# Time mixing: carries and keep argument on ScalarE instead of VectorE, with a new periodic order of all engines

### What is the reference?

```python
shifted = pad(x[:, :-1])                       # x of the step before
r, k, v = mix(x, shifted, time_mix_*) @ W_*.T  # three products
w, u = -exp(time_decay), time_first
def step((a, bst), (kt, vt)):                  # along the sequence, per channel
    wk = kt + u
    p = max(bst, wk)
    e1, e2 = exp(bst - p), exp(wk - p)
    out = (e1 * a + e2 * vt) / (e1 + e2 + EPS)
    ww = bst + w
    p2 = max(ww, kt)
    e1b, e2b = exp(ww - p2), exp(kt - p2)
    return (e1b * a + e2b * vt, p2 + log(e1b + e2b + EPS)), out
x2 = x + group_norm(sigmoid(r) * wkv) @ W_o.T
out = x2 + ffn(layernorm(x2))
```

### What was edited?

The carries of peak, log mass and accumulator, and the keep argument, are made by ScalarE instead of VectorE. The keep argument is now the Relu of the negated value, and the exponential takes scale -1 in turn. At the first block of a sequence the carry copies from two small constant tiles, where VectorE used a memset. The order inside `period` is changed on all engines: among other things the load of x tile 2 comes behind tiles 0 and 3, the input statistics are spread out, `gap` of the second pair is moved to the end of the period and `accumulate` of group 0 to the beginning of the next, and the sigmoids stand in two groups, each followed by a preload of the table with logarithm and exponential.

```diff
 # SyncE, period
                 load_x(s + 1, 1)
-                load_x(s + 1, 2)
                 load_x(s + 1, 0)
                 load_x(s + 1, 3)
                 load_residual(q - 1, 0)
                 store(q - 1, 0)
+                load_x(s + 1, 2)
 ...
 # ScalarE
+            def peak_carry(s, p):
+                if not mixes(s):
+                    return
+                if s > 0:
+                    act.wait_ge(peak_made, (s - 1) * C + 2 * p + 2)
+                    act.wait_ge(gap_made, (s - 1) * PAIRS + p + 1)
+                    act.wait_ge(add_arg, (s - 1) * C + 2 * p + 2)
+                    act.wait_ge(share_made, (s - 1) * C + 2 * p + 2)
+                    act.wait_ge(keep_arg, (s - 1) * C + 2 * p + 2)
+                before = lowest[:] if s % NB == 0 else G[:, pair(p), T:T + 1]
+                f(G[:, pair(p), 0:1], before, ACT.Copy).then_inc(peak_in, 1)
+
+            def log_carry(s, p):
 ...
+                f(L[:, pair(p), 0:1], before, ACT.Copy).then_inc(logm_in, 1)
+
+            def acc_carry(s, p):
 ...
+                f(A[:, pair(p), 0:1], before, ACT.Copy).then_inc(acc_in, 1)
+
+            def keep_argument(s, g):
+                act.wait_ge(gap_made, s * PAIRS + g // 2 + 1)
+                if g == 0:
+                    act.wait_ge(mass_made, (s + 1) * C)
+                elif g == 2:
+                    act.wait_ge(acc_made, s * C + 2)
+                f(E_ps[:, g % 2, :], G[:, g, 0:T], ACT.Relu, bias=neg_decay[:, g:g + 1], scale=-1.0).then_inc(keep_arg, 1)
+
             def keep(s, p):
-                f(E_ps[:], E_ps[:], ACT.Exp).then_inc(keep_made, 1)
+                f(E_ps[:], E_ps[:], ACT.Exp, scale=-1.0).then_inc(keep_made, 1)
 ...
 # ScalarE, period (old order)
-                sigmoid_r(s - 1, 2)
-                share(s - 1, 0)
-                y_high(q - 1, 3)
-                share(s - 1, 1)
                 share(s - 1, 2)
                 share(s - 1, 3)
-                sigmoid_r(s - 1, 3)
                 if mixes(s - 1):
                     act.preload_act_table_set(LOG_EXP)
 ...
 # ScalarE, period (new order, the stretch of the sigmoids)
                 sigmoid_r(s - 1, 0)
                 sigmoid_r(s - 1, 1)
+                mix_high(s, KIND_K, 1)
+                y_high(q - 1, 3)
+                log_carry(s, 0)
+                share(s - 1, 0)
+                share(s - 1, 1)
+                if mixes(s - 1):
+                    act.preload_act_table_set(LOG_EXP)
+                log_carry(s, 1)
+                x_log(s + 1, 0)
                 sigmoid_r(s - 1, 2)
+                sigmoid_r(s - 1, 3)
+                mix_high(s, KIND_K, 2)
                 share(s - 1, 2)
                 share(s - 1, 3)
                 if mixes(s - 1):
                     act.preload_act_table_set(LOG_EXP)
+                x_rstd(s + 1, 0)
+                peak_carry(s, 0)
 ...
 # VectorE
-            def peak_carry(s, p):
-                    v.memset(G[:, pair(p), 0:1], LOWEST).then_inc(peak_in, 1)
-                    v.tensor_copy(G[:, pair(p), 0:1], G[:, pair(p), T:T + 1]).then_inc(peak_in, 1)
-            def keep_argument(s, g):
-                v.tensor_scalar(E_ps[:, g % 2, :], G[:, g, 0:T], decay[:, g:g + 1], 0.0,
-                                ALU.add, ALU.min).then_inc(keep_arg, 1)
 ...
 # VectorE, period (new order, its beginning and end)
+                accumulate(s - 1, 0)
                 accumulate(s - 1, 1)
                 past_minus_v(s - 1, 0)
                 x_stats(s + 1, 0)
+                residual(q - 1, 0)
+                add_v(s - 1, 1)
                 mix(s, KIND_K, 0)
                 mix(s, KIND_K, 1)
 ...
                 keep_shift(s + 1)
                 add_v(s, 0)
+                head_variance(s - 1)
                 head_affine(s - 1)
-                accumulate(s, 0)
+                gap(s, 1)
```

More of the change, by code:

```diff
@@ L50, in time_mixing @@
         ln_eps = sb("ln_eps", [P, 1])
+        lowest = sb("lowest", [P, 2, 1])
+        zero = sb("zero", [P, 2, 1])
         mixc = sb("mixc", [P, 3, C])
@@ L198, in period @@
                 store(q - 1, 0)
+                load_x(s + 1, 2)
                 load_residual(q - 1, 1)
                 store(q - 1, 1)
-                load_residual(q - 1, 3)
                 load_residual(q - 1, 2)
                 store(q - 1, 2)
+                load_residual(q - 1, 3)
                 store(q - 1, 3)
@@ L259, in period @@
                 q = s - NB
-                mix_low(s - 1, KIND_R, 2)
-                mix_low(s - 1, KIND_R, 3)
                 y_low(q - 1, 0)
@@ L265, in period @@
                 difference(s, 1)
+                y_low(q - 1, 2)
                 difference(s, 2)
                 mix_low(s, KIND_K, 0)
+                mix_low(s, KIND_K, 1)
                 difference(s, 3)
-                y_low(q - 1, 2)
                 y_low(q - 1, 3)
-                mix_low(s, KIND_K, 1)
                 mix_low(s, KIND_K, 2)
@@ L279, in period @@
                 mix_low(s, KIND_R, 1)
+                mix_low(s, KIND_R, 2)
+                mix_low(s, KIND_R, 3)
             weight_low(KIND_K)
@@ L360, in period @@
                 q = s - NB
-                project(s - 1, KIND_R, 0, [3])
-                project(s - 1, KIND_R, 1, range(C))
+                project(s - 1, KIND_R, 2, range(C))
                 turn(s, 2)
@@ L365, in period @@
                 out_product(q - 1, 0)
-                project(s - 1, KIND_R, 2, range(C))
+                out_product(q - 1, 1)
                 project(s - 1, KIND_R, 3, [0])
@@ L369, in period @@
                 project(s - 1, KIND_R, 3, [2])
-                out_product(q - 1, 1)
+                project(s - 1, KIND_R, 3, [3])
+                out_product(q - 1, 2)
                 project(s, KIND_K, 0, [0])
                 project(s, KIND_K, 0, [1])
-                project(s - 1, KIND_R, 3, [3])
-                out_product(q - 1, 2)
                 project(s, KIND_K, 0, [2])
@@ L382, in period @@
                 project(s, KIND_K, 3, [3])
-                out_product(q - 1, 3)
                 project(s, KIND_V, 0, [0])
@@ L386, in period @@
                 turn(s + 1, 0)
+                out_product(q - 1, 3)
                 project(s, KIND_V, 0, [2])
@@ L395, in period @@
                 project(s, KIND_R, 0, [0])
-                head_means(s - 1)
                 project(s, KIND_R, 0, [1])
                 project(s, KIND_R, 0, [2])
+                head_means(s - 1)
+                project(s, KIND_R, 0, [3])
                 head_squares(s - 1)
+                project(s, KIND_R, 1, range(C))
                 turn(s + 1, 1)
@@ L486, in mass_log @@
                 f(L[:, pair(p), 1:], L[:, pair(p), 1:], ACT.Ln, bias=eps[:]).then_inc(log_made, 1)
+            def peak_carry(s, p):
[10 more added lines that the diff above has]
+            def log_carry(s, p):
+                if not mixes(s):
+                    return
+                if s > 0:
+                    act.wait_ge(log_made, (s - 1) * PAIRS + p + 1)
+                    act.wait_ge(gap_made, (s - 1) * PAIRS + p + 1)
+                before = zero[:] if s % NB == 0 else L[:, pair(p), T:T + 1]
+                f(L[:, pair(p), 0:1], before, ACT.Copy).then_inc(logm_in, 1)
+            def acc_carry(s, p):
+                if not mixes(s):
+                    return
+                if s > 0:
+                    act.wait_ge(acc_made, (s - 1) * C + 2 * p + 2)
+                    act.wait_ge(gated, (s - 1) * PAIRS + p + 1)
+                before = zero[:] if s % NB == 0 else A[:, pair(p), T:T + 1]
+                f(A[:, pair(p), 0:1], before, ACT.Copy).then_inc(acc_in, 1)
+            def keep_argument(s, g):
+                if not mixes(s):
+                    return
+                act.wait_ge(gap_made, s * PAIRS + g // 2 + 1)
[4 more added lines that the diff above has]
+                f(E_ps[:, g % 2, :], G[:, g, 0:T], ACT.Relu, bias=neg_decay[:, g:g + 1], scale=-1.0).then_inc(keep_arg, 1)
             def keep(s, p):
@@ L561, in weight_high @@
                     f(w_hi[:, n, c, :], stage[n][:, c, :], ACT.Copy).then_inc(w_hi_made, 1)
-            act.wait_ge(const_made, 2)
+            act.wait_ge(const_made, 4)
             def period(s):
                 q = s - NB
-                normed(q - 1, 0)
                 normed(q - 1, 1)
@@ L571, in period @@
                 y_high(q - 1, 0)
-                x_norm(s, 3)
+                y_high(q - 1, 1)
                 copy_turned(s, 2)
-                y_high(q - 1, 1)
+                add_argument(s - 1, 2)
                 copy_turned(s, 3)
-                add_argument(s - 1, 2)
+                keep_argument(s - 1, 2)
+                acc_carry(s - 1, 1)
                 add_argument(s - 1, 3)
+                add(s - 1, 1)
+                y_high(q - 1, 2)
+                keep_argument(s - 1, 3)
                 keep(s - 1, 1)
-                add(s - 1, 1)
                 mix_high(s, KIND_K, 0)
```

(92 more changed lines are left out.)

### What did one profiled run look like?

The page is one execution under the profiler, slowest core; times in us unless marked ns, Lnnn a source line. Parts: engine busy times, 40 slices in busy tenths (PEclk is TensorE's granted clock), DMA queues, the critical chain, the costliest instruction groups (busy, mean ns, idle before and its releaser), DMA issues.

```text
span 2580.3 us, 28379 instructions
## 1 busy us (share of the span) xinstructions
PE 2334.0 (90%) x9936; PEld 1852.5 (72%) x9936; DVE 1294.4 (50%) x1725; ACT 1119.8 (43%) x1763; POOL 807.2 (31%) x599
## 2 busy tenths in 40 slices
PE   4776888888888886699999999999999999999999
PEld 3555666666666664488888888888888888888887
DVE  6989999999999982313313214214115115115112
ACT  5766777777777763223223223223223223123221
POOL 3334445445445542232032131131131231230220
PEclk9888899999999998899999999999999999999999
DMA  3010111111111112322222223222223232223211
GB/s 98 17 33 17 39 52 53 49 50 50 54 54 62 38 53 95 118 89 79 77 90 82 67 85 90 66 82 94 70 74 92 68 90 82 80 72 92 64 54 58
DMA packets 166325, 175.96 MB, mean 68 GB/s; under 512 B 13616, under 2 KB 103728, under 8 KB 166192
## 3 DMA queue, kind: packets, MB, share of 16 engines
q1 hardware_dynamic: 166192, 174.12, 21.8%
HBM read 140.52 MB, written 33.55 MB: 67 GB/s over the span
## 4 chain that ended last, share of the span: by engine, by line
PE 58%; DVE 0%; DMA 0%; ACT 0%; issue 0%; SPq 0%; ACTq 0%
PE gate_ps L1176 6%; PE gate_ps L1178 6%; PE gate_ps L1177 6%; PE up_ps L1176 6%; PE up_ps L1178 6%; PE up_ps L1177 6%; PE down_ps L1205 6%; PE down_ps L1207 6%; PE down_ps L1206 6%; PE turn_ps L1169 1%; DMA xt<-x 0%; DVE xT_lo L1329 0%; DVE xt L1322 0%; ACT xT_hi L1252 0%; DVE bn L1312 0%
## 5 line engine op out<-in xcount | busy, mean ns | idle before, releaser
L1139 POOL TENSOR_TENSOR w_lo<-w_in,w_hi 128x512 fp32r<-128x512 f32 x176 | 223.2, 1290 | 1105.4 <-ACT w_hi L1235 1105.4
L1339 DVE TENSOR_TENSOR hid<-up_ps,gated 128x512 f32<-128x512 f32 x176 | 121.7, 692 | 825.4 <-PE up_ps L1178 824.1
L248 POOL TENSOR_TENSOR mix_lo<-mixed,mix_hi 128x512 fp32r<-128x512 f32 x192 | 301.9, 1587 | 393.6 <-ACT mix_hi L450 393.6
L319 PE MATMUL acc_ps<-mix_hi,w_hi 128*128 128x512 f32 x768 | 325.5, 424 | 100.8 <-DVE G L724 48.9
L1257 ACT ACTIVATE gated<-gate_ps 128x512 f32<-128x512 f32 x176 | 105.1, 597 | 668.7 <-PE gate_ps L1178 668.6
L320 PE MATMUL acc_ps<-mix_lo,w_hi 128*128 128x512 f32 x768 | 313.5, 408 | 0.0
L321 PE MATMUL acc_ps<-mix_hi,w_lo 128*128 128x512 f32 x768 | 313.5, 408 | 0.0
L1176 PE MATMUL gate_ps<-xT_hi,w_hi 128*128 128x512 f32 x704 | 279.3, 397 | 2.8 <-DVE xT_lo L1329 2.8
L1205 PE MATMUL down_ps<-w_hi,hid_hi 128*128 128x512 f32 x704 | 280.1, 398 | 0.0
L1178 PE MATMUL gate_ps<-xT_hi,w_lo 128*128 128x512 f32 x704 | 278.9, 396 | 0.0
L1177 PE MATMUL gate_ps<-xT_lo,w_hi 128*128 128x512 f32 x704 | 278.9, 396 | 0.0
(11 more groups left out here) (116 smaller groups left out, 4068.8 us busy)
## 6 DMA issues: line engine op xcount, KB each, us to landing
w_in<-w SPq DMA_DIRECT2D x264, 256.0 KB, 3.4
xres<-x SPq DMA_DIRECT2D x128, 256.0 KB, 2.9
xin<-x SPq DMA_DIRECT2D x64, 256.0 KB, 2.8
x<-xout SPq DMA_DIRECT2D x64, 256.0 KB, 2.0
xt<-x SPq DMA_DIRECT2D x32, 512.0 KB, 4.2
out<-xout SPq DMA_DIRECT2D x64, 256.0 KB, 3.2
rw<-wT_k SPq DMA_DIRECT2D x1, 1024.0 KB, 5.7
rw<-wT_v SPq DMA_DIRECT2D x1, 1024.0 KB, 7.8
```

The lines of the kernel that those rows point to most:

```text
L248: g_.tensor_tensor(mix_lo[:, c, :], mixed[:, chunk(kind, s, c) % RING, :], mix_hi[:, c, :].bitcast(F32), ALU.subtract).then_inc(lo_made, 1)
L319: pe.matmul(acc_ps[:, g, :], hi, mix_hi[:, c, :], start=(c == 0), stop=False)
L1139: g_.tensor_tensor(w13_lo[:, f % R, n], w13_in[:, f % 2, n], w13_hi[:, f % R, n].bitcast(F32), ALU.subtract).then_inc(w13_low, 1)
```

### How long did it take before?

| | |
|---|---|
| time, median of 3 | 2577.9 us |
| profiled execution | 2582.0 us, its span 2580.3 us |
| granted TensorE clock, mean | 0.97 of full speed |
| busy over the span | PE 2334.0, DVE 1294.4, ACT 1119.8, POOL 807.2 us |
| one period (block) of time mixing, from one accumulator carry on VectorE (609.97 us) to the same of the next block (666.72 us) | 56.75 us |
| first feed-forward matmul, in the chain that ended last | 1072.52 us |

### What was expected?

VectorE was taken to set the pace; after the change ScalarE, TensorE and VectorE would stand at 47 to 50 us, period 53.5, 3.3 less; times 16 blocks, 53 us off, giving 2525 us, range 2482 to 2572.

### Faster or slower?

The kernel now needs 0.98% less time.

The changed kernel took 2552.9 us (median of 4 runs, 2550.35 to 2555.66), the kernel before 2578.4 us in the same comparison: a ratio of 0.9902, 95% interval 0.9885 to 0.9919, or 25.5 us less. It is faster, as forecast, but by half of the forecast 53 us. The span of its profiled execution is 2552.5 us.

A forecast was written before the change was run, and what follows sets the result against it.

The forecast's parts named there:

- the forecast 53 us: Whole kernel: 3.3 us less per time-mixing period, times 16 blocks, makes 53 us less; feed-forward untouched.
- VectorE stood on the path: Time mixing: VectorE sets the pace, busy 92.5 us in a 100 us stretch, against TensorE 84.1 and ScalarE 75.4.
- ScalarE's sum: ScalarE per period: 43 us plus arguments 2.7, table loads 2.6 and carries 1.5 comes to about 50 us.
- the wait for the reload of xin: VectorE's input statistics: wait of 2.2 us per period, almost all its idle; most should go with the reordered loads.
- The step that failed: VectorE per period: 5.6 us off 52.5 leaves about 47; with imperfect interlocking of queues, period 53.5 us, 3.3 less.
- the 3 us for the carries: VectorE: six carry copies, 24.6 us in the stretch, were counted as 3 us per period taken off.
- The rival in the prediction: ScalarE's idle, about 14 us per period, stays behind VectorE's results: period about 60, 2630 us; chance of slower 0.17.

### Why was the prediction right in sign and wrong in size?

The main cause of the measured gain: per period the change takes off VectorE what the profile shows as 5.9 us of work (keep arguments 23.5 us, carries 23.9 us in eight periods), and the new order lets a part of that come off the period: 2.6 us in the first four, 1.3 us once the output product runs, 26.5 us over the 15 intervals between blocks. Neither half does it by itself. With the new order but the operations back on VectorE the kernel took 2571.9 us against 2578.6 before; with the operations moved but the old order, 2583.5 us; with both, 2552.9 us.

Several steps were right. VectorE stood on the path. ScalarE's sum was 50 us per period, and 398.0 / 8 = 49.7 us was measured. And the wait for the reload of xin nearly went (18.2 to 2.8 us in eight periods), though it was not "almost all" of VectorE's idle: it was 2.2 us per period, and 100 - 92.5 us in the stretch of 100 makes 4.3.

The step that failed is the one from the work moved to what VectorE has left and to the period: 5.6 us off 52.5 leaves 47, which with TensorE and ScalarE under 50 us makes a period of 53.5 us. Measured per period, over eight with an output product (the idle is the period less the busy time):

| | forecast before, after, change | measured before, after, change |
|---|---|---|
| VectorE busy, us | 52.5, 47, -5.6 | 55.5, 51.3, -4.2 |
| VectorE idle, us | 4.3, 6.5, +2.2 | 3.2, 6.1, +2.9 |
| period, us | 56.8, 53.5, -3.3 | 58.7, 57.4, -1.3 |

The levels of busy time and period were 2 to 3 us too low, because one stretch of 100 us and one period stood for all. Of the 2.0 us that are missing in the change, about 1.4 is the busy time and about 0.7 the idle.

First, the busy time: of the 47.4 us that the moved instructions showed in eight periods only 33.3 came off. The other 14.1 us, 1.8 per period, came back in instructions that the change does not touch, while GpSimd worked: the copy of two mass carries went from 161 to 708 ns, the product with v from 1225 to 1600 ns. The term that was mis-sized is the 3 us for the carries. Their rows were mostly waiting: at the shortest times in the trace the 36 copies take 5.5 of their 23.3 us, and the other 17.8 us, 2.2 per period, stood beside GpSimd. The copies went to ScalarE, where they take 0.2 us each; VectorE went on meeting GpSimd, and the waits fell to other instructions. The Trainium skill's page "GPSIMD Engine Reference", section "8. Key points", says that GpSimd shares its SBUF interfaces with VectorE and contends with VectorE instructions in a 2-port mode or with two SBUF inputs. For two SBUF inputs the trace agrees: such instructions were stretched, by up to 1.1 us, and all 43 VectorE instructions that took over 15% longer than the shortest of their group, in eight periods, ended a fixed time behind a GpSimd instruction. That the small copies ran in a 2-port mode no run here shows. With GpSimd computing only half the columns of the low parts (of the mixed inputs and the normalised rows) the changed kernel got 14.5 us shorter (2538.4 us), with VectorE's busy time 14.0 us lower in eight periods and its idle nearly the same: so once the output product runs this stretch costs time, and is not only slack under another name. TensorE's clock and GpSimd's earlier results went with it and are not separated. In the four periods ahead of it VectorE's busy time fell too, by 10.9 us, and the length did not.

Second, the idle: it rose by 2.9 us per period. The reload's wait was not removed but replaced, by one of 4.5 us at the first residual (36.0 us in eight periods), which also hangs on the transposes at the seam of two periods. With the moved operations in the old order nearly all that came off the busy time became such waiting: VectorE's busy time fell by 29.9 us in eight periods, its idle rose by 28.9. Part of the work that was moved had stood just in those waits.

The two also change into each other, which is why mending one of them gave nothing. With the normalised rows taken out of ScalarE's chain at the seam the idle fell by 15.7 us in eight periods and the busy time rose by 14.2 (2550.0 us). With the load of the first residual put first, the wait stayed at about 3.8 us, for TensorE's product ended hardly earlier than the load had landed (2549.7 us).

The rival in the prediction, that ScalarE's idle of 14 us stays and the period grows to 60 us, did not come true: ScalarE's idle fell from 14.5 to 7.6 us per period. It came nearest in the old order, where the moved operations gained nothing. With the four sigmoids in one group, and so two table loads less per period, 2.6 us of ScalarE's work, the kernel took 2546.9 us, 6 us less than the changed one, all in the four periods without an output product (216.9 to 211.1 us).

What stays open: which part of the new order lets the move pay. Loading x tile 0 ahead of tile 2, with later statistics, is by itself not it: added to the moved operations in the old order it made the kernel slower, 2608.5 us. The 38.8 us of wait at the load came back as 36.6 us of wait for the differences from the same transposes, and VectorE's busy time rose by 23.4 us in eight periods, with the mixing stretched beside GpSimd (867 to 1121 ns in the mean). No run moved the first residual to a later place in VectorE's order, and each half of the change was tried in one placement only. And no run named one chain that holds the 57 us of a period with an output product.

### What carries over to other kernels?

Work taken off an engine that is 94% busy is worth its length only where the engine does not wait; look at where each moved instruction stood, and if it filled a wait, expect the wait to grow by it. Sums per engine give a floor for a period and not a period: add the idle that the order leaves, counted over whole periods, and check whether another engine's results, not the named load, end it. Where VectorE and GpSimd work at once on SBUF tiles, VectorE's busy time is no fixed sum; count each group at its own shortest time, and what lies above it as contention that the next order may bring back elsewhere. An instruction that is mostly such waiting is worth its shortest time when it is moved, not its mean.

### What did the runs show of the hardware?

A VectorE copy of two columns took 0.15 us alone and up to 1.26 us beside GpSimd; a product of two SBUF tiles 1.21 us alone and up to 2.22; GpSimd's difference of 1.04 us took 2.04 us at such a meeting. In eight periods of the changed kernel, all 43 VectorE instructions that took over 15% longer than the shortest of their group had met a running GpSimd instruction and ended behind its end by 0.02 to 0.03 us (small ones), 0.54 to 0.55 us (mixing) or 1.08 us (products of 1024 columns); in the kernel before, 46 of 46 did the same. VectorE's keep argument in the kernel before, which reads one SBUF tile and writes PSUM, stayed between 679 and 755 ns in all 32 cases of eight periods, 13 of them over 30% beside GpSimd. On ScalarE the same carries took 0.19 to 0.21 us each, where VectorE had shown means of 0.5 to 0.8 us; all 22 stretched ones on VectorE ended 0.02 to 0.03 us behind a GpSimd instruction.
